# First tiles and block 0 laid out anew, and maxima and row sums taken across partitions by VectorE in an attention and routed-expert layer

### What is the reference?

```python
xn = layernorm(x)                       # x: (8, 4096, 1024) fp32
Q, K, V = xn @ Wq.T + bq, xn @ Wk.T + bk, xn @ Wv.T + bv
attn = softmax(Q @ K.T / 32) @ V        # full attention, one head of width 1024
e = argmax(xn @ gate_w.T)               # one of 8 experts for each token
out = x + attn + xn + xn @ expert_w[e].T
```

### What was edited?

Four things. (1) First tiles: the bias row of V is loaded as one row of 4 KB and spread over the partitions by a matmul, in place of a load of 512 KB; loads of x wait for those of Wv one at a time; TensorE starts on tile 0 as soon as the first rows of Wv are there, and ScalarE and VectorE take their small steps in another order. (2) Block 0: the 256 one-column matmuls that gave each key its bias term are left out; Q' of block 0 has a 257th column that carries it, and the scores of block 0 go to the PSUM of PV's outputs. (3) The maxima and row sums across partitions are taken on VectorE by turns of 32x32, for every block but the last row sum, and the maximum stands ahead of the running maximum of its step. (4) Routing moves from step 108 to 112, gate products are dealt out anew, the gathers for experts go ahead of GpSimd's sums, the first PV step of a block does its first 128 queries first, and the sums of the last four steps are done by TensorE.

```diff
@@ -23,39 +23,50 @@
 FIN = NP - 4
 LEAD = 20
 NX = 39
-R0 = 108
+R0 = 112
 C0 = R0 + 16
 SKIP = 65536.0
 ROUTE_AT = {R0 + s: k for k, s in enumerate((0, 3, 4, 5, 6, 7, 8, 11))}
-PRE = 8
 G0 = -2
 
 
 def half(n):
 
-    return 2 * C0 + 1 + 32 * n // 5
+    return 2 * C0 + 1 + 31 * n // 5
+
+
+def units_in(k):
+
+    if k in (12, 14):
+        return 0
+    return 2 if k in (3, 7, 11) else 1
 
 
 def units_before(c):
 
-    return min(4 * NT, PRE + max(0, c - G0) * 11 // 10)
+    return min(4 * NT, min(8, (c + LEAD) // 2)
+               + sum(units_in(k % 16) for k in range(G0, c)))
...
+EARLY = (14, 16, 18, 20, 22, 24, 26, 28, 30, 27, 29, 31)
+AFTER = {9: 14, 11: 16, 13: 18, 15: 20, 17: 22, 19: 24, 21: 26, 23: 28, 25: 30,
+         26: 27, 27: 29, 28: 31}
 
 
 def early(i):
 
-    return i % 2 == 0 and 14 <= i
...
 
 
 T_AT = {half(n): n for n in range(NX)}
 H0_AT = {half(n) + 2: n for n in range(NX)}
 H1_AT = {half(n) + 4: n for n in range(NX)}
-BASE_AT = {c + 1: u // 4 for c in range(G0, NP)
+BASE_AT = {c + 1: u // 4 for c in range(-LEAD, NP)
            for u in range(units_before(c), units_before(c + 1)) if u % 4 == 3}
-BASE_AT[-LEAD] = 1
 LAST = max(NP, half(NX - 1) // 2 + 6)
 
 GROUPS = [(i,) for i in range(6)] + [(i, i + 1) for i in range(6, NT, 2)]
-STAT_AFTER = {1: 4, 2: 5, 3: 6, 4: 7, 5: 8}
+STAT_AFTER = {0: 4, 1: 5, 2: 6, 3: 7, 5: 8}
 STAT_AFTER.update({i: i // 2 + 6 for i in range(6, NT - 6, 2)})
 
 
...
@@ -298,36 +321,34 @@
             def g_row(e):
                 return gw_h[:, e * D:(e + 1) * D]
 
-            load_x(0)
-            sy.dma_start(identb[:], idmb_h).then_inc(ld_id, 16)
             def store_xn(i):
                 sy.wait_ge(a_xnb, i + 1)
                 sy.dma_start(s_xnb[i * 128:(i + 1) * 128, :],
                              xnb[:, (i % 4) * D:(i % 4 + 1) * D]).then_inc(st_xnb[i % 4], 16)
 
+            load_x(0)
             load_x(1)
+            sy.wait_ge(ld_wv[0], 16)
             load_x(2)
+            sy.wait_ge(ld_wv[2], 16)
             load_x(3)
-            sy.wait_ge(ld_wv[2], 16)
+            sy.wait_ge(ld_wv[4], 16)
             load_x(4)
-            store_xn(0)
-            sy.wait_ge(ld_wv[4], 16)
-            sy.dma_start(bvb[:], bvb_h).then_inc(ld_bv, 16)
-            store_xn(1)
             sy.wait_ge(ld_wv[6], 16)
...
@@ -418,15 +439,22 @@
                 g.dma_start(wt[:, k * D:(k + 1) * D],
                             wh[k * 128:(k + 1) * 128, :]).then_inc(ld_wqk, 16)
 
-            g.wait_ge(ld_x[0], 16)
-            for k in range(8):
+            def load_wv(k):
                 g.dma_start(Wv[:, k * D:(k + 1) * D],
                             wv_h[k * 128:(k + 1) * 128, :]).then_inc(ld_wv[k], 16)
+
+            g.memset(oneb, 1.0).then_inc(p_one, 1)
+            g.wait_ge(ld_x[0], 16)
+            for k in range(3):
+                load_wv(k)
             for k, ts in enumerate(GROUPS):
                 g.wait_ge(a_rstd, k + 1)
                 cs = slice(ts[0], ts[-1] + 1)
                 g.tensor_tensor(nmr[:, cs], nmean[:, cs], rstd[:, cs],
                                 op=Alu.mult).then_inc(p_nmr, 1)
+                if k == 0:
+                    for n in range(3, 8):
+                        load_wv(n)
                 if k >= 6:
                     load_wqk(k - 6)
...
@@ -463,7 +491,7 @@
                     adds += 1
                     g.wait_ge(p_add, adds)
                     g.tensor_tensor(acc[:], acc[:], P1, op=Alu.add).then_inc(p_sum, 1)
-                if G % 8 == 7:
+                if G % 8 == 7 or G == FIN // 2 - 1:
                     g.wait_ge(p_sum, G + 1)
                     g.tensor_tensor(acc[:, 0:256], acc[:, 0:256], acc[:, 256:512],
                                     op=Alu.add).then_inc(p_fold, 1)
...
@@ -520,8 +548,15 @@
             owed = []
             issued = 0
             for c in range(-LEAD, LAST + 1):
+                for h in (2 * c - 1, 2 * c):
+                    if h in T_AT and T_AT[h] + 1 < NX:
+                        gather_x(T_AT[h] + 1)
+                    if h in H0_AT and H0_AT[h] + 1 < NX:
+                        gather_w(H0_AT[h] + 1, 0)
+                    if h in H1_AT and H1_AT[h] + 1 < NX:
+                        gather_w(H1_AT[h] + 1, 1)
                 G = (c + 3) // 2
-                if c % 2 == 1 and 0 <= G < 8 * NB and G % 8 > 1:
...
@@ -617,7 +646,7 @@
 
             for k in range(4):
                 stat(k)
-            v.wait_ge(ld_bv, 16)
+            v.wait_ge(a_bv, 1)
             pV = [pO[0], pO[1], pS]
             for i in range(NT):
                 v.wait_ge(t_V, i + 1)
...
@@ -664,42 +694,76 @@
                     v.drain()
                     v.sem_inc(v_rd, 1)
 
-            for u in range(PRE):
-                unit2(u)
-
             def runmax(j):
                 k = j % 16
                 b = j // 16
                 v.wait_ge(a_S, j + 1)
-                ps = pS[:, (j % 2) * 512:(j % 2 + 1) * 512]
+                ps, rn = pS[:, (j % 2) * 512:(j % 2 + 1) * 512], run[:]
+                if b == 0:
+                    ps, rn = pO3[1 - j % 2][:, :, 0:256], pair(run[:])
                 if k == 0:
-                    if b >= 1:
-                        v.wait_ge(t_mT, b)
-                    v.tensor_copy(run[:], ps).then_inc(v_max, 1)
+                    v.tensor_copy(rn, ps).then_inc(v_max, 1)
                 else:
                     v.drain()
-                    v.tensor_tensor(run[:], run[:], ps, op=Alu.max).then_inc(v_max, 1)
+                    v.tensor_tensor(rn, rn, ps, op=Alu.max).then_inc(v_max, 1)
                 if k == 15:
                     v.drain()
                     v.tensor_tensor(run[:, 0:256], run[:, 0:256], run[:, 256:512],
-                                    op=Alu.max).then_inc(v_fold, 1)
+                                    op=Alu.max)
+
+            def across(square, op):
+
+                v.drain()
+                v.transpose(pM[:, 0:256], square)
+                v.drain()
+                v.tensor_reduce(X4[:, 0:8], pM[:, 0:256].rearrange("p (k a) -> p k a", k=8),
+                                axis=AX, op=op)
+                v.drain()
+                for g in range(1, 4):
+                    v.tensor_copy(X4[0:32, 8 * g:8 * g + 8], X4[32 * g:32 * g + 32, 0:8])
+                v.drain()
+                v.tensor_reduce(M4[0:32, :], X4[0:32, :].rearrange("p (g k) -> p k g", g=4),
+                                axis=AX, op=op)
+                v.drain()
 
             def rowmax(b):
 
-                v.wait_ge(t_mT, b + 1)
                 if b == 0:
                     v.wait_ge(a_vb, 1)
-                v.tensor_reduce(mx[:], pM[:, 0:256].rearrange("p (q k) -> p q k", q=2),
-                                axis=AX, op=Alu.max)
-                v.drain()
-                v.tensor_tensor(mx[:], mx[:], cq[:, 2 * b:2 * b + 2], op=Alu.add)
-                v.drain()
-                v.tensor_tensor(mx[:], mx[:], cq[:, 2 * b:2 * b + 2],
-                                op=Alu.subtract).then_inc(v_mx, 1)
+                    for g in range(4):
+                        v.tensor_copy(cqL[:].rearrange("p (i g) -> p i g", g=4)[:, :, g],
+                                      cq[32 * g:32 * g + 32, :])
+                across(run[:, 0:256], Alu.max)
+                v.tensor_tensor(M4[0:32, :], M4[0:32, :], cqL[:, 8 * b:8 * b + 8], op=Alu.add)
+                v.drain()
+                v.tensor_tensor(M4[0:32, :], M4[0:32, :], cqL[:, 8 * b:8 * b + 8],
+                                op=Alu.subtract)
+                v.drain()
+                for g in range(1, 4):
+                    v.tensor_copy(M4[32 * g:32 * g + 32, :], M4[0:32, :])
+                v.drain()
+                v.transpose(pM[:, 256:512],
+                            M4[:].unsqueeze(2).to_broadcast([128, 8, 32])).then_inc(v_mx, 1)
+
+            def row_sums(b):
+
+                if b == NB:
+                    v.wait_ge(t_l, 1)
+                    v.reciprocal(linv[:], pM[:, 0:2]).then_inc(v_l, 1)
+                    return
+                v.wait_ge(p_fold, b)
+                across(acc[:, 0:256], Alu.add)
+                v.reciprocal(M4[0:32, :], M4[0:32, :])
+                v.drain()
+                for g in range(4):
+                    v.tensor_copy(linv[32 * g:32 * g + 32, :],
+                                  M4[0:32, :].rearrange("p (q g) -> p q g", g=4)[:, :, g])
+                v.drain()
+                v.sem_inc(v_l, 1)
 
             def sub(G):
                 if G % 8 == 0:
-                    v.wait_ge(t_mB, G // 8 + 1)
+                    v.drain()
                 o = 512 * ((2 * G) % LEAD)
                 s4 = ring[:, o:o + 1024].rearrange("p (t q) -> p t q", t=4)
                 v.tensor_tensor(s4, s4, pM[:, 256:512].unsqueeze(1).to_broadcast([128, 4, 256]),
@@ -825,15 +889,15 @@
 
             for c in range(-LEAD, LAST + 1):
                 if c % 16 == 14 and 0 <= c < NP:
```

(242 more changed lines are left out.)

18 lines of the change are left out of this document (9 added, 9 removed).

### What does the profiler show before the change?

One profiled execution on the slowest core, in us unless ns is written; L12 is line 12 of the kernel. 1 busy time (PEld: TensorE's weight loads), 2 busy tenths in 40 slices (PEclk: granted clock), 3 DMA queues, 4 the chain that ended last, 5 costly groups with the idle time before them and its releaser, 6 DMA issues.

```text
span 1408.4 us, 24895 instructions; the slowest of 8 cores (1403.4 to 1408.4 us)
## 1 busy us (share of the span) xinstructions
PE 1342.0 (95%) x8904; PEld 830.2 (59%) x9042; DVE 765.6 (54%) x1116; ACT 569.4 (40%) x742; POOL 573.4 (41%) x522
## 2 busy tenths in 40 slices
PE   4799989999999999999999899999999999999996
PEld 2344454447666666666666566666666666666642
DVE  3588588872887877878787732222232222323230
ACT  3465313334444434444443243344343343434341
POOL 1010000000445445454353445555556465565565
PEclk9899989999999999999999999999999999999999
DMA  9788677972257766686653144554636364445445
GB/s 215 223 220 223 168 182 180 242 213 91 76 135 150 147 154 134 134 173 136 153 111 82 37 92 80 129 129 83 135 63 138 79 135 83 109 74 128 74 66 121
DMA packets 59193, 186.53 MB, mean 132 GB/s; under 512 B 15584, under 2 KB 15968, under 8 KB 56480
## 3 DMA queue, kind: packets, MB, share of 16 engines
q0 software_dynamic: 28768, 86.29, 36.5%
q1 hardware_dynamic: 26272, 83.96, 18.8%
q10 hardware_dynamic: 4032, 14.68, 3.1%
HBM read 203.22 MB, written 87.29 MB: 206 GB/s over the span
## 4 chain that ended last, share of the span: by engine, by line
PE 87%; issue 3%; ACT 3%; DVE 2%; DMA 2%; DVEq 2%; POOL 1%; ACTq 1%; SPq 0%; POOLq 0%
PE pS L1129 29%; PE pO L1144 27%; PE pE L1183 9%; PE pO L1113 6%; PE pO L1038 5%; PE pS L1038 3%; PE pS L1113 2%; PE pO L1085 1%; PE pE L1175 1%; ACT stag L990 1%; DVEq L680 1%; ACT ring L1013 1%; PE pM L1029 1%; DVE run L681 0%; PE pS L1085 0%
## 5 line engine op out<-in xcount | busy, mean ns | idle before, releaser
L1129 PE MATMUL pS<-Qb,xnT 128*128 128x256 bf16 x4096 | 486.9, 273 | 4.4 <-DVE run L681 3.5
L1144 PE MATMUL pO<-V,ring 128*128 128x512 bf16 x1917 | 463.9, 380 | 11.3 <-ACT stag L990 5.8
L1129 PEld LDWEIGHTS pS<-Qb,xnT 128*128 128x128 bf16 x4096 | 398.9, 98 | 100.5 <-issue 7.6
L681 DVE TENSOR_TENSOR run<-run,pS 128x512 f32<-128x512 f32 x240 | 165.0, 687 | 451.5 <-ACT ring L1001 445.6
L1001 ACT COPY ring<-pS 128x512 f32<-128x512 f32 x256 | 149.8, 585 | 481.6 <-PE pS L1129 474.4
L1144 PEld LDWEIGHTS pO<-V,ring 128*128 128x128 bf16 x2016 | 195.5, 98 | 203.9 <-issue 13.5
L603 DVE SCALAR_TENSOR_TENSOR dump<-px,nmean,G 128x1024 uint8<-128x1024 f32 x192 | 256.8, 1338 | 19.6 <-issue 4.0
L462 POOL TENSOR_TENSOR acc<-acc,ring 128x512 f32<-128x512 f32 x112 | 170.2, 1519 | 198.4 <-ACT ring L1013 197.4
L705 DVE TENSOR_TENSOR ring<-ring,pM 128x1024 f32<-128x1024 f32 x128 | 154.6, 1212 | 3.6 <-PE pM L1225 1.9
L1013 ACT ACTIVATE ring<-ring,cst_s 128x1024 bf16<-128x1024 f32 x128 | 147.5, 1153 | 2.3 <-DVE ring L705 2.2
L1183 PE MATMUL pE<-We,xgT 128*128 128x512 bf16 x603 | 142.9, 379 | 1.7 <-ACT xgT L965 0.5
(11 more groups left out here) (130 smaller groups left out, 867.9 us busy)
## 6 DMA issues: line engine op xcount, KB each, us to landing
px<-x SPq DMA_DIRECT2D x64, 512.0 KB, 4.8
xin<-x SPq DMA_DIRECT2D x32, 512.0 KB, 6.4
s_W<-ewp POOLq DMA_DIRECT2D x32, 512.0 KB, 8.6
out<-px SPq DMA_DIRECT2D x32, 512.0 KB, 6.0
out<-stag POOLq DMA_DIRECT2D x30, 512.0 KB
s_xnb<-xnb SPq DMA_DIRECT2D x32, 256.0 KB, 4.9
s_Q<-Qst ACTq DMA_DIRECT2D x14, 512.0 KB, 5.5
Qb<-s_Q ACTq DMA_DIRECT2D x14, 512.0 KB
```

The lines of the kernel that those rows point to most:

```text
L681: v.tensor_tensor(run[:], run[:], ps, op=Alu.max).then_inc(v_max, 1)
L1129: mm = t.matmul(pS[:, o:o + 256], xnT4[:, 2 * k + kt, dc, :], Qb4[:, b % 2, dc, :], start=(dc == 0), stop=(dc == 7))
L1144: mm = t.matmul(pO[q][:, h * 512:(h + 1) * 512], ptile(c, kt, q), V3[:, 2 * k + kt, h * 512:(h + 1) * 512], start=(k + kt == 0), stop=(k = ...
```

### What were the times without the change?

| | |
|---|---|
| time, median of 3 (lowest) | 1410.54 us (1409.68) |
| profiled execution: time, span of its slowest core | 1409.95 us, 1408.4 us |
| TensorE busy | 1342.0 us (95%) |
| VectorE, ScalarE, GpSimd busy | 765.6, 569.4, 573.4 us |
| chain that ended last: TensorE, issue | 87%, 3% |
| TensorE waits for the eviction of PV (L990) | 5.8 us, 12 times |
| TensorE waits for GpSimd's row sums (L468) | 1.0 us, once |
| TensorE waits for a gathered expert tile | 3.1 us, once |
| one gate product (L603) and its read-out | 1338 and 81 ns |
| running maximum of a step (L681) | 687 ns |
| subtraction for two steps (L705) | 1212 ns |
| VectorE reduce of 128x256 fp32 (L692), 2-column operations (L695) | 415 ns, 161 ns |

### What was expected?

The prediction took TensorE, busy 95% of the span, to set the time. Gains of 42 to 44 us less 6 us of new waits left 37, giving 1374 us, range 1361 to 1389.

### Faster or slower?

The kernel now needs 1.0% more time.

The change makes the kernel a little slower: 1425.57 us against 1409.99 us on the same chip, ratio 1.0101 (95% interval 1.0081 to 1.0121). The forecast was 1374 us. The profiled execution took 1425.48 us, its slowest core 1423.9 us. Medians and ratios here are over executions at an undisturbed clock; where only a few of those were had, their times are given one by one.

A forecast was written before the change was run, and what follows sets the result against it.

The forecast's parts named there:

- 6 us of such waits: Ends of early blocks: VectorE's maximum chains give back 3 us in block 0, up to 0.5 in each of the next seven.
- fp32 work: TensorE in each block: turns and row sums across partitions leave its queue, 0.84 us a block, 13 us in 16 blocks.
- What TensorE's queue gave up: TensorE: 256 one-column matmuls go, 12 us and up to 2 more from the clock; fp32 work goes, 13 us.
- What VectorE's chains cost: First half of attention: a maximum's chain of about 3.5 us nearly fits the slack of a step; 6 us back in all.
- the new order of PV's first step: Ends of blocks: TensorE's waits for PV's eviction, 5.8 us in all, should shrink by 4 us.
- its terms: Outside the third part: one-column matmuls 12 us, up to 2 more; first tiles 10; waits for PV's eviction 4; end 3.
- First tiles: Start of the kernel: TensorE's waits for xnT and slow matmuls shrink, as tile 3's statistics no longer trail a V eviction; 10 us.
- The end: End of the kernel: earlier gathers and shorter last sums give some 3 us.
- The strongest way to the other side: All blocks: VectorE chains stall TensorE 3 us each, 257-wide matmuls run at half rate (28 us); about 1450 us; slower had 0.04.

### Why was the prediction wrong?

**Main cause.** Maxima and row sums across partitions, taken on VectorE, hold TensorE up at the ends of the first eight blocks of queries. The prediction set 6 us of such waits against 13 us of fp32 work that TensorE loses, a gain of 7; in sum it was a loss of 35. With the maxima and row sums across partitions back on TensorE and all else of the change kept, the kernel took 1390.67 us, against 1425.57 us with the whole change and 1409.7 us before. The same work put on VectorE in the kernel before, alone, made it 32 us slower (1441.83 us). It costs because VectorE has no room there: it is 81% busy between 361 and 773 us, and around an end of a block its queue runs from 513.1 to 535.8 us without a gap over 0.2 us. With the gate products of the attention loop cut to 64 of 1024 columns, and all of the new work still on VectorE, the kernel took 1390.59 us (one execution, in which most of those products are left out and other experts are chosen). That this is due to the load alone is argued and not shown: two gate products, 3.0 us, also stand right ahead of a maximum's chain whose input is ready, and one, 1.3 us, ahead of a row sum's, and no run moved them.

**What TensorE's queue gave up: right.** The 256 one-column matmuls took 12.0 us ahead of the first Q' matmul, and the slower clock behind them 2.6 us more in Q'; the prediction had 12 and up to 2. The fp32 work was put at 0.84 us a block. Where VectorE has time, in the seven late blocks, the new work put alone into the kernel before gave 1.0 us a block (527.4 to 520.3 us), and as a part of the whole change 0.6 (528.3 to 524.0). The mechanism was right in that half.

**What VectorE's chains cost: the step that failed.** The prediction had the length of a chain about right (3.5 us for a maximum; the timeline has 3.4, and 2.9 for a row sum), and set it against the slack of one step of 3.5 us: half a microsecond a block, 3 us in block 0. Measured against the changed kernel with this work back on TensorE, the six blocks behind block 0 took 4.3 us more each, and block 0 took 8.5 us more up to its eviction. It missed three things.

- The two chains stand two steps apart on an engine that is some 80% busy in this stretch, so the first one delays the second. The row sum alone makes TensorE wait 1.4 us for PV's eviction; with the maximum's chain ahead of it 2.4 us, and the opening running maximum 0.9 to 1.4 us. The sum had no term for what a row sum's chain does to the eviction, and took 4 us off there for the new order of PV's first step. Without the chains that order did its part, and the wait fell from 5.8 to 0.6 us; with them it went to 18.3.
- A wait that is moved is not gone. With the opening running maximum put right behind the first turn, its wait fell from 15.2 to 2.3 us, the eviction's grew from 18.3 to 28.3 us, and the kernel took 1424.49 us.
- The clock. At one end of a block eight PV matmuls took 3.04 us behind the waits and sixteen score matmuls 2.48, in place of 1.89 and 1.91: 1.7 us that no wait shows. The three together, 1.1, 2.4 and 1.7 us less the 0.84 of fp32 work, make 4.4 us a block, which fits the 4.3 measured (365.4 against 339.8 us in six blocks). In block 0 a wait of 5.2 us had 2.7 us of slower clock behind it.

How the 35 us part between the two chains is known only roughly: without the maximum's chain the kernel took 1397.2 to 1397.8 us (28 us less), without the row sum's 1411.9 to 1413.1 us (13 less, with a new wait of its own of 14.1 us). The parts sum to more than the whole, as each chain makes the other's wait worse.

**The other three parts: short by a third.** With this work back on TensorE the rest of the change gave 19 us (1409.7 to 1390.67), where its terms summed to 29 to 31. The gap lies at the two ends.

**First tiles: not mended.** 10 us were forecast, on the ground that tile 3 would no longer wait for statistics behind an eviction of V; V ended 3.3 us earlier. That wait stayed. Tile 3's turned activations (xnT) stand in ScalarE's queue behind tile 4's small steps, and VectorE takes tile 4's statistics behind the eviction of V's first tile, which came at 38.0 us in place of 29.5; TensorE waited 4.3 us for them (5.0 before), and tile 3 began V at 43.1 us, where it had at 37.5. A second wait was new: tile 2's load of x was put behind the first rows of Wv, VectorE waited 13.4 us for it, and tile 1's xnT, which stood behind tile 2's statistics, held TensorE up for 6.7 us.

**The end: wrong sign.** 3 us less were forecast, and the stretch behind the eviction of the last block but one took 3.2 us more. TensorE no longer waits there for a gathered tile of tokens (3.1 us before), but for gathered weights, 5.3 us in two waits; the gather behind the longer one, 3.5 us, stands behind a scatter in GpSimd's queue, and the eight matmuls after that wait took 3.40 us in place of 1.89. Waits for gathered weights show in every kernel with the new order (4.1 to 6.7 us in all) and were not tried by themselves.

The strongest way to the other side, as the prediction put it, named the right engine with a wrong size: it had 3 us for each chain in all sixteen blocks and score matmuls of 257 columns at half rate. The late blocks lose nothing, and the wide matmuls ran at 118 ns each, against 114 before.

By the Trainium skill, page "VectorE: DVE Perf Modes", section "Rules for kernel authors", a 32x32 turn within a bank is fastest on VectorE, and chained operations call for few operations. A turn of 128x256 fp32 took 460 ns here; no run turned such squares on another engine, and the fp32 turns of 128x128 that TensorE had instead moved its next matmul by 0.22 us. Most of a chain's time is not the turn, by the groups of lines (busy us, mean ns):

```profile
L723 DVE COPY X<-X 32x8 f32<-32x8 f32 x93 | 16.2, 174 | 3.1
...
L719 DVE TENSOR_REDUCE X<-pM 128x8 f32<-128x256 f32 x31 | 13.2, 425 | 2.3
...
L759 DVE COPY linv<-M 32x2 f32<-32x2 f32 x60 | 9.7, 162 | 1.7
...
L717 DVE STREAM_TRANSPOSE pM<-run 128x256 f32<-128x256 f32 x16 | 7.4, 460 | 1.6 <-issue 0.7
```

A copy of 32x8 elements takes 174 ns, a quarter of the 687 ns of a running maximum 64 times as wide. Between its first turn and its last a maximum has ten instructions in six steps, each of which waits for the one ahead. By the Trainium skill, the same page, section "The TRN2 errata — SBUF-src ops pay a fixed extra latency per instruction", an operation of VectorE that reads SBUF pays a fixed cost per instruction, which weighs most where the operand is small. The trace agrees: a copy of 8 elements a partition takes 174 ns, one of 2 elements 162.

### What carries over to other kernels?

Before work moves from the bottleneck to an engine "with time to spare", take that engine's busy share in the very stretch, and list all that stands behind the new work in its queue and whom each item frees; here a chain of 3.4 us, set against a step of 3.5, did not fit twice within three steps on an engine that was 80% busy. The same edit can gain in one half of a kernel and lose in the other: here 1.0 us a block gained where VectorE had no gate products, and 5.4 lost where it had. When a wait vanishes, look at the next thing that the engine frees before counting it as won, and add the slower clock behind each new idle gap of TensorE.

### What did the runs show of the hardware that was not expected?

How much of the clock a short wait of TensorE costs goes with its length, but not strictly. In stretches of 18 us around each of the seven ends of a block in the first half, the granted clock was:

| kernel | waits at an end of a block, us | granted clock, seven ends |
|---|---|---|
| change, only row sums on VectorE | 1.2 to 1.9 | 1.00 seven times |
| change, only maxima on VectorE | 1.9 to 2.1 | 1.00 six times, 0.91 once |
| whole change | 0.9 to 1.4, then 2.3 to 3.0 | 1.00 once, 0.91 six times |
| change, running maximum moved | 3.4 to 4.0 | 1.00 once, 0.91 five times, 0.81 once |
| kernel before, with this work alone | 2.6 to 5.3 | 0.91 five times, 0.81 twice |

The same waits do not always bring the same clock: with the whole change, waits of 1.1 and 2.3 us at the first end left it at 1.00, and 0.9 and 2.4 us at the third brought 0.91; with the running maximum moved, one wait of 3.4 us left it at 1.00 and one of 3.5 brought 0.81. What decides was not settled. By the Trainium skill, page "TensorE: Matmul & The Clock Gate", "Part 1: The HAM clock gate (the "warmup" mystery)", the gate has two states, 1.2 and 2.4 GHz, and activity releases the throttle; the rates here fit these (3.04 us for eight matmuls that took 1.89, part of them at half rate).
